# x_proj of a state-space layer accumulated in one place of a PSUM bank, and taken by one ScalarE activation

## The edit

The two products of x_proj now accumulate in the same 64 partitions of the bank (`start` with the first, `stop` with the second). One activation of ScalarE reads the sum from PSUM, adds the row of ones as a bias of each partition and writes dbc; it takes over the waits that VectorE's addition had. The copy of the second half and VectorE's addition are gone, and with them one semaphore.

```diff
                 elif name == "x_proj":
                     pe.wait_ge(s_u, G * (n + 1))
-
                     for g in range(G):
-                        last = pe.matmul(p_m[XP * g:XP * (g + 1), :], wx3[:, g, :], u[:, g, :], start=True, stop=True)
+                        last = pe.matmul(p_m[0:XP, :], wx3[:, g, :], u[:, g, :], start=g == 0, stop=g == G - 1)
                     last.then_inc(s_dbcp, 1)
...
-                elif name == "x_part":
-
+                elif name == "x_rows":
                     act.wait_ge(s_dbcp, n + 1)
-                    act.activation(sq[0:XP_ROWS, :], p_m[XP:XP + XP_ROWS, :], ACT.Copy).then_inc(s_xpart, 1)
+
+                    wait(act, s_dtp, G * n)
+                    wait(act, s_rows, 16 * n)
+                    wait(act, s_x1, n - 1)
+                    if n == 0:
+                        act.wait_ge(s_one_row, 1)
+                    act.activation(dbc[0:XP_ROWS, :], p_m[0:XP_ROWS, :], ACT.Identity,
+                                   bias=one_row[0:XP_ROWS, :]).then_inc(s_xsum, 1)
...
-                    put(o + 4, "x_part", c + 1)
+                    put(o + 4, "x_rows", c + 1)
...
-                elif name == "x_sum":
-                    dve.wait_ge(s_xpart, n + 1)
-
-                    wait(dve, s_dtp, G * n)
-                    wait(dve, s_rows, 16 * n)
-                    wait(dve, s_x1, n - 1)
-                    if n == 0:
-                        dve.wait_ge(s_one_row, 1)
-                    dve.scalar_tensor_tensor(out=dbc[0:XP_ROWS, :], in0=p_m[0:XP_ROWS, :], scalar=one_row[0:XP_ROWS, :],
-                                             in1=sq[0:XP_ROWS, :], op0=ALU.add, op1=ALU.add).then_inc(s_xsum, 1)
...
-                    put(o + 5, 0, "x_sum", c + 1)
```

More of the change, by code:

```diff
@@ L381, in two_layer_graph_kernel @@
         s_z, s_zcopy, s_gate = sem("s_z"), sem("s_zcopy"), sem("s_gate")
-        s_dbcp, s_xpart, s_xsum, s_dbc = (sem(n) for n in ("s_dbcp", "s_xpart", "s_xsum", "s_dbc"))
+        s_dbcp, s_xsum, s_dbc = (sem(n) for n in ("s_dbcp", "s_xsum", "s_dbc"))
         s_dtp, s_abs, s_sp, s_dtsum, s_dt, s_dtu, s_yinit = (sem(n) for n in (
@@ L940, in _ @@
             take_x(0)
-            for name in ("norm", "moves", "in_x", "silu", "log_exp", "x_part", "rows", "softplus", "dt_copy"):
+            for name in ("norm", "moves", "in_x", "silu", "log_exp", "x_rows", "rows", "softplus", "dt_copy"):
                 step(name, 0)
@@ L1219, in _ @@
             dve.tensor_scalar(scale2[:, :], scale2[:, :], 1.0, 1.0, ALU.add, ALU.add).then_inc(s_scales, 1)
-            for name in ("stats", "turn", "moves", "taps0", "taps1", "x_sum", "dt_sum", "dtu"):
+            for name in ("stats", "turn", "moves", "taps0", "taps1", "dt_sum", "dtu"):
                 step(name, 0)
```

## The program it belongs to

```python
def _mamba(h, w_in, conv_w, conv_b, w_xp, w_dt, b_dt, A_log, D_skip, w_out):
    xz = h @ w_in                                   # 4096x128 @ 128x512
    xc, z = (xz[:, :D_INNER], xz[:, D_INNER:])      # D_INNER = 256
    xpad = jnp.pad(xc, ((D_CONV - 1, 0), (0, 0)))
    xconv = sum((xpad[k:k + L] * conv_w[:, k] for k in range(D_CONV))) + conv_b
    u = jax.nn.silu(xconv)
    dbc = u @ w_xp                                  # 4096x256 @ 256x40: "x_proj"
    dt = jax.nn.softplus(dbc[:, :DT_RANK] @ w_dt + b_dt)
    B = dbc[:, DT_RANK:DT_RANK + D_STATE]           # DT_RANK = 8, D_STATE = 16
    C = dbc[:, DT_RANK + D_STATE:]
    A = -jnp.exp(A_log)
    dA = jnp.exp(dt[:, :, None] * A[None])
    dBu = dt[:, :, None] * B[:, None, :] * u[:, :, None]
    ...                                             # scan over the 4096 rows, D_skip, gate
    return y @ w_out

h = jax.nn.relu(adj @ x @ gcn_w + gcn_b)            # adj is 4096x4096
h = layernorm(h) * ln_g + ln_b
x1 = layernorm(x + _mamba(h, ...))                  # as the kernel names it
# second layer: adj @ x1 and adj @ x2, three 128x128 relu layers each, merged by Wm, residual, norm
```

## Baseline

| | |
|---|---|
| median of 3 runs | 802.35 us (801.98 to 802.37) |
| profiled execution, its own time | 803.16 us |
| span of the profile | 801.4 us |
| granted TensorE clock, mean over the span | 0.998 of full |
| TensorE matmul busy | 791.5 us (99%) |
| VectorE busy | 627.0 us (78%) |
| ScalarE busy | 437.6 us (55%) |
| GpSimd busy | 619.9 us (77%) |

### Its profile

The page is one execution under the profiler, slowest core; times in us unless marked ns, Lnnn a source line. Parts: engine busy times, 40 slices in busy tenths (PEclk is TensorE's granted clock), DMA queues, the critical chain, the costliest instruction groups (busy, mean ns, idle before and its releaser), DMA issues.

```text
span 801.4 us, 7647 instructions
## 1 busy us (share of the span) xinstructions
PE 791.5 (99%) x2100; PEld 364.4 (45%) x2100; DVE 627.0 (78%) x882; ACT 437.6 (55%) x827; POOL 619.9 (77%) x300
## 2 busy tenths in 40 slices
PE   8999999999999999999999999999999999999996
PEld 4444444444454444544454445444544454444454
DVE  0055999999998988999999998988889888983135
ACT  0165576477637764776468645763475646331235
POOL 0004999999998989899989997979789899980036
PEclk9999999999999999999999999999999999999999
DMA  9989867776865999999869977899777896888702
GB/s 324 371 341 360 263 239 255 251 258 198 277 217 191 345 387 362 340 373 374 264 236 371 373 264 244 321 352 367 279 258 283 305 350 217 301 313 271 255 26 80
DMA packets 63966, 229.52 MB, mean 286 GB/s; under 512 B 7458, under 2 KB 8500, under 8 KB 45364
## 3 DMA queue, kind: packets, MB, share of 16 engines
q1 hardware_dynamic: 24948, 158.63, 52.5%
q10 hardware_dynamic: 38976, 70.41, 27.6%
HBM read 226.38 MB, written 2.62 MB: 286 GB/s over the span
## 4 chain that ended last, share of the span: by engine, by line
PE 96%; DVE 1%; ACT 1%; DMA 1%; issue 0%; ACTq 0%; DVEq 0%
PE p_x L527 54%; PE p_x L557 16%; PE p_two L557 11%; PE p_m L628 2%; PE p_m L644 2%; PE p_dA L727 2%; PE p_two L618 1%; PE p_m L611 1%; PE p_two L605 1%; PE p_m L648 1%; PE p_m L593 1%; PE p_two L598 1%; PE p_m L640 1%; PE p_m L586 1%; DMA x_s<-x_tiles 1%; PE p_h L727 1%
## 5 line engine op out<-in xcount | busy, mean ns | idle before, releaser
L527 PE MATMUL p_x<-ring,x_s 128*128 128x512 f32 x1024 | 453.5, 594 | 1.2 <-DMA x_s<-x_tiles 1.2
L1282 POOL TENSOR_TENSOR bh<-spread,dtu 128x1024 f32<-128x1024 f32 x127 | 299.9, 2361 | 38.8 <-DVE bh L1225 37.5
L1291 POOL TENSOR_TENSOR y<-y,prod 128x1024 f32<-128x1024 f32 x120 | 282.7, 2356 | 49.2 <-DVE prod L1049 40.4
L527 PEld LDWEIGHTS p_x<-ring,x_s 128*128 128x128 f32 x1024 | 192.3, 190 | 244.7 <-issue 241.6
L1036 DVE TENSOR_TENSOR_SCAN p_h<-p_dA,state,bh 128x512 f32<-128x512 f32 x224 | 276.2, 1279 | 21.3 <-ACT p_dA L737 7.2
L737 ACT ACTIVATE p_dA<-dt,A 128x512 f32<-128x512 f32 x256 | 171.9, 685 | 130.7 <-DVE p_h L1036 130.2
L1049 DVE TENSOR_TENSOR prod<-p_h,spread_C 128x1024 f32<-128x1024 f32 x120 | 145.7, 1215 | 4.5 <-DMA spread_C<-bc_rows 3.5
L557 PE MATMUL p_x<-ring,x 128*128 128x512 f32 x304 | 136.9, 592 | 0.0
L557 PE MATMUL p_two<-ring,x 128*128 128x512 f32 x208 | 94.3, 593 | 0.0
L557 PEld LDWEIGHTS p_x<-ring,x 128*128 128x128 f32 x304 | 57.4, 190 | 71.6 <-issue 71.6
L432 POOL TENSOR_SCALAR dtu<-prod,mv,rstd 128x128 f32<-128x128 f32 x26 | 20.3, 796 | 59.2 <-ACT rstd L1002 59.2
(11 more groups left out here) (141 smaller groups left out, 611.1 us busy)
## 6 DMA issues: line engine op xcount, KB each, us to landing
ring<-adj_blocks SPq DMA_DIRECT2D x145, 1024.0 KB, 7.2
spread_C<-bc_rows ACTq DMA_DIRECT2D x128, 256.0 KB, 5.9
spread<-bc_rows ACTq DMA_DIRECT2D x127, 256.0 KB, 5.2
ring<-adj_blocks SPq DMA_DIRECT2D x8, 256.0 KB, 7.2
x_s<-x_tiles ACTq DMA_DIRECT2D x7, 256.0 KB, 7.7
x_s<-x_tiles SPq DMA_DIRECT2D x7, 256.0 KB, 6.1
out_tiles<-dtu SPq DMA_DIRECT2D x6, 256.0 KB, 2.0
pack<-pack_w SPq DMA_DIRECT2D x1, 640.0 KB, 6.9
```

The lines of the kernel that those rows point to most:

```text
L527: return pe.matmul(bank[:, :], tiles[:, JT * m + jt, :], ring[:, i % RING, jt, :], start=opens, stop=closes)
L1282: pool.tensor_tensor(bh[:, i % 3, :, :], both(spread[:, q, :]), dtu[:, c % 2, :, :], ALU.mult).then_inc(s_bmul, 1)
L1291: pool.tensor_tensor(y[:, c % 2, :, :], y[:, c % 2, :, :], prod[:, i % 2, :, :], ALU.add).then_inc(s_acc, 1)
```

## On the chip

The kernel now needs 0.84% more time.

The changed kernel takes 809.15 us (median of 6 runs, 808.73 to 810.28), the one before 802.46 us in the same comparison (6 runs, 801.98 to 803.49). The ratio is 1.0084, with a 95% interval of 1.0073 to 1.0094: 6.7 us slower. The profiled spans are 808.3 us against 801.4 us, at a mean granted clock of 0.999 against 0.998, so the clock has no part in it.

What follows compares the result with a forecast made beforehand. The prediction took TensorE, busy 791.5 of 801.4 us, to bound the kernel around x_proj. Eight steps of 0.71 us more, 5.7 us, with next to nothing back, took 802.35 us to 808.0 us; range 806.3 to 809.4 us.

Steps and rivals of the forecast that it cites:

- The size of the step: x_proj on TensorE: two products in series take 1.72 us, 0.71 us more per step, 5.7 us over eight chunks.
- The chain from the step to dbc: From x_proj towards the dt product: shortens about as much as the product lengthens, with no new wait of TensorE.
- The way in which the kernel would have become faster: VectorE and scans set the tempo; TensorE's 9.9 us idle hides the longer product: 796.6 us; chance of faster 0.04.

## Review

### Why the kernel became slower, and what the prediction had right and wrong

The main cause: the two products of x_proj, which wrote two halves of the partitions, ran side by side in 1.01 us, and the change made them follow each other, in 1.86 us. TensorE is busy 99% of the span, so eight times 0.85 us, 6.8 us, went to the end. With the products alone accumulated, and the copy and VectorE's addition kept, the kernel took 809.16 us, as the whole change (809.15 us). With the products side by side again and ScalarE's single activation kept, which leaves the second half's contribution out of dbc, it took 802.44 us, against 802.76 us for the kernel before in the same comparison.

- The prediction said that TensorE bounds the kernel around x_proj and that what occupies it longer moves the end. That was right. The adjacency products behind the step took 6.21 us before and after, only later, and the spans differ by 6.9 us where eight steps give 6.8 us.
- It said that the two products had run side by side. That was right. With one of the two left out the step took 1.00 us and the kernel 802.22 us, against 802.76 us for the kernel before, so the second product had been free or nearly so (the ratio is 0.9989, with 0.9978 to 1.0 as its interval).
- The size of the step was wrong. The prediction took the serial step as twice a full-width product, 1.72 us, 0.71 us more than before and 5.7 us in all. A step with 64-column weights takes 0.14 us more than its records at their usual pace of 0.43 us, and this comes from the switch between 64-column and full-width weights. The 0.14 us was in the 1.01 us that the prediction subtracted, but not in the 1.72 us that it subtracted from. The serial step took 1.86 us, the difference was one whole product, 0.85 us, and the sum 6.8 instead of 5.7 us. With weights 128 columns wide the step did take 1.72 us. The predicted 808.0 us was thus about 1.1 us below the measured 809.15 us. The range of 806.3 to 809.4 us held the result with 0.25 us to spare at its upper end; it did so by its width, since no term of the sum stood for the switch.
- ScalarE's activation was put at about 0.59 us, as the copy that it replaces; it took 0.682 us. It lies off the path that sets the end, so this cost nothing that can be measured. The chain from the step to dbc was expected to become about as much shorter as the product becomes longer. It was 2.65 us in each step, against 2.5 us in the shortest steps before, where nothing held it up, and 4.8 us in the longest, so the shortest way became 0.15 us longer.
- It said that next to nothing comes back from the removed addition of VectorE. That was right. VectorE's busy time fell by 4.6 us, but its wait ahead of the next step of the same chain, the addition for dt, grew from 16.0 to 28.5 us; with the addition gone and the products side by side it was 22.7 us, so about half of the growth follows the removal. None of TensorE's waits in the profile was for that chain. The way in which the kernel would have become faster, with VectorE's 5.8 us coming back whole and 796.6 us as its time, is ruled out: with that addition gone and the products side by side the ratio was 0.9994 (0.9985 to 1.0004).

### What to carry to other kernels

Where TensorE is the bound, count its occupied time and not its instructions: two products of 64 weight columns that write different halves of the partitions cost the time of one here (1.01 us), and accumulating them "for free" in one place cost a whole product more (1.86 us). An addition taken off an engine that waits anyway only makes it wait longer. When a serial time is estimated and a concurrent one is subtracted from it, take both with weights of the same width, so that what a switch of width costs is in both or in neither.

### What the runs showed of the hardware that was not expected

- A float32 step of 64-column weights between full-width products costs about 0.34 us more than the same step with 128-column weights: 0.14 us in the step (1.86 against 1.72 us) and 0.20 us in the products behind it (6.21 against 6.01 us). Weights of twice the width, half of them useless, made the kernel with accumulated products 2.7 us faster (806.49 against 809.15 us). The weight load after such a switch starts after 0.76 to 0.81 us of idle time, against 0.24 us between loads of one width.
- One ScalarE activation from PSUM of 48x512 float32 took 0.682 us as Identity with a bias of each partition, 0.593 us as a plain Copy, and 0.590 us as Copy with a scale of zero.
